# Causal attention: the value product moved between the score pairs, the row maxima gathered at the end of a step

## The edit

The step now holds scores 0 and 1, the whole value product of two steps back, scores 2 and 3, and then all ring jobs of the step. The probability buffers become three for each pair of heads. ScalarE's wait for a free probability buffer and its copy of the finished accumulator `pv` (`z_out`) move one step later accordingly; the number and kind of operations stay.

```diff
+V_LAG = 2
+PRS = V_LAG + 1
...
-        pr = [[sb(f"pr{p}{v}", [P, 2, CH]) for v in range(2)] for p in range(2)]
+        pr = [[sb(f"pr{p}{v}", [P, 2, CH]) for v in range(PRS)] for p in range(2)]
...
+        def probs(n3, s):
+
+            return (n3 * NS + s) % PRS
...
-                            if h == 0 and (has_prev or s >= 2):
-                                act.wait_ge(pv_done, NS * n + s - 1)
+                            if h == 0 and (has_prev or s >= PRS):
+                                act.wait_ge(pv_done, NS * n + s - PRS + 1)
...
-                        if s == FIRST[c] and c > 0:
+                        if s == FIRST[c] + V_LAG - 1 and c > 0:
                             z_out(n, c - 1, has_next)
-                        if s == 0 and has_prev:
+                        if s == V_LAG - 1 and has_prev:
                             z_out(n - 1, CB - 1, True)
...
-                        for part in range(3):
-                            if part < 2:
-                                scores(n, u, s, 2 * part)
-                                scores(n, u, s, 2 * part + 1)
-                            elif s > 0:
-                                values(n, r, u, s - 1)
-                            elif has_prev:
-                                values(n - 1, r if u else r - 1, (u + 2) % 3, NS - 1)
-                            for job in jobs[(part * len(jobs) + 2) // 3:((part + 1) * len(jobs) + 2) // 3]:
-                                ring_job(job, base, k, n, None if job[0] == "z" else (u + job[2]) % 3)
-                                k += 1
+                        for part in range(2):
+                            scores(n, u, s, 2 * part)
+                            scores(n, u, s, 2 * part + 1)
+                            if part == 0 and s >= V_LAG:
+                                values(n, r, u, s - V_LAG)
+                            elif part == 0 and has_prev:
+                                values(n - 1, r if u else r - 1, (u + 2) % 3, NS + s - V_LAG)
+                        for job in jobs:
+                            ring_job(job, base, k, n, None if job[0] == "z" else (u + job[2]) % 3)
+                            k += 1
...
-                values(QUADS - 1, (QUADS - 1) // 3, (QUADS - 1) % 3, NS - 1)
+                for s in range(NS - V_LAG, NS):
+                    values(QUADS - 1, (QUADS - 1) // 3, (QUADS - 1) % 3, s)
```

More of the change, by code:

```diff
@@ L693, in group @@
                             pool_alone.wait_ge(exp_done, GH * (NS * n + s) + 2 * p + 2)
-                            tile = pr[p][s % 2][:, :, q0:q0 + P]
+                            tile = pr[p][probs(u, s)][:, :, q0:q0 + P]
                             nc.gpsimd.affine_select(out=tile, in_=tile, compare_op=ALU.is_ge, fill=0.0, base=0,
@@ L720, in group @@
                             act.wait_ge(sc_ready, GH * (NS * n + s) + h + 1)
-                            if h == 0 and (has_prev or s >= 2):
-                                act.wait_ge(pv_done, NS * n + s - 1)
-                            nc.scalar.activation(pr[h // 2][s % 2][:, h % 2, q0:], sc[bank(u, s, h)][:, q0:], ACT.Exp).then_inc(exp_done, 1)
-                        if s == FIRST[c] and c > 0:
+                            if h == 0 and (has_prev or s >= PRS):
+                                act.wait_ge(pv_done, NS * n + s - PRS + 1)
+                            nc.scalar.activation(pr[h // 2][probs(u, s)][:, h % 2, q0:], sc[bank(u, s, h)][:, q0:], ACT.Exp).then_inc(exp_done, 1)
+                        if s == FIRST[c] + V_LAG - 1 and c > 0:
                             z_out(n, c - 1, has_next)
-                        if s == 0 and has_prev:
+                        if s == V_LAG - 1 and has_prev:
                             z_out(n - 1, CB - 1, True)
@@ L781, in values @@
                     for h in range(GH):
-                        ins = pe.matmul(pv[VROWS * h:VROWS * h + VW, q0:], vq[u][:, j, h], pr[h // 2][s % 2][:, h % 2, q0:],
+                        ins = pe.matmul(pv[VROWS * h:VROWS * h + VW, q0:], vq[u][:, j, h], pr[h // 2][probs(u, s)][:, h % 2, q0:],
                                         start=s == FIRST[c], stop=s + 1 == FIRST[c + 1])
```

## The program it belongs to

```python
Q = (xn @ WQ + bQ)  # and K, V; 16 heads of DH = 16 columns
scores = jnp.einsum('bhqd,bhkd->bhqk', Q, K) / scale
scores = jnp.where(causal, scores, jnp.float32(-100000.0))
A = jax.nn.softmax(scores, axis=-1)
Z = jnp.einsum('bhqk,bhkd->bhqd', A, V)
out = jnp.einsum('bhsd,de->bse', Z, WO) + jnp.float32(h) * bO
```

## The kernel as it stood

| | before |
|---|---|
| time, median of 3 runs | 2477.41 us (2475.45 to 2480.3) |
| the profiled execution | 2475.76 us, span 2474.1 us |
| TensorE matmul busy | 2311.9 us, 93% |
| VectorE busy | 1672.8 us, 68% |
| ScalarE busy | 1404.7 us, 57% |
| GpSimd busy | 418.6 us, 17% |
| exponentials (L723), 2560 | 1181.6 us busy |
| masked maxima (L840), 1024 | 901.8 us busy |
| maxima matmuls (L746) | 733.1 us busy |
| score matmuls (L766) | 751.9 us busy |
| value matmuls (L783) | 581.4 us busy |

### One profiled run, no edit

How to read it: one execution, slowest core, us unless ns; L and a number is a source line. 1 busy time by engine, 2 the same in 40 slices (tenths; PEclk the granted TensorE clock), 3 DMA queues, 4 the chain that set the end, 5 groups by cost and what they waited for, 6 DMA issues and landing times. The chain is left out here.

```text
span 2474.1 us, 77247 instructions
## 1 busy us (share of the span) xinstructions
PE 2311.9 (93%) x29024; PEld 1078.4 (44%) x29024; DVE 1672.8 (68%) x3383; ACT 1404.7 (57%) x2950; POOL 418.6 (17%) x835
## 2 busy tenths in 40 slices
PE   7995599999999999999999999999999899999999
PEld 4552133343333434334333343443433366656566
DVE  5775688888878888888888888889895111111111
ACT  4442067777767777677776777777778611111110
POOL 4551411110111101111011110111101310303000
PEclk9997599999999999999999999999999999999999
DMA  6889511212212222122121211222100221212111
GB/s 197 266 262 201 93 37 46 44 43 42 49 43 43 47 41 49 41 43 49 38 49 42 47 47 39 49 45 45 30 8 9 90 86 37 84 67 68 68 68 34
DMA packets 110873, 166.08 MB, mean 67 GB/s; under 512 B 14450, under 2 KB 90628, under 8 KB 110532
## 3 DMA queue, kind: packets, MB, share of 16 engines
q1 hardware_dynamic: 107780, 156.18, 24.5%
q0 software_dynamic: 1248, 4.28, 0.5%
q10 hardware_dynamic: 1504, 0.92, 0.1%
HBM read 100.90 MB, written 60.29 MB: 65 GB/s over the span
## 5 line engine op out<-in xcount | busy, mean ns | idle before, releaser
L723 ACT ACTIVATE pr<-sc 128x512 f32<-128x512 f32 (+3 forms) x2560 | 1181.6, 542 | 505.5 <-PE sc L766 498.8
L840 DVE CUSTOM_DVE_ANT_0 ring<-ring,mask 128x640 f32<-128x640 f32 (+7 forms) x1024 | 901.8, 909 | 96.8 <-PE ring L746 82.2
L746 PE MATMUL ring<-ks,qs 96*32 96x512 bf16 (+3 forms) x11008 | 733.1, 345 | 71.5 <-DVE mx L840 30.7
L766 PE MATMUL sc<-qs,ks 99*32 99x512 bf16 (+3 forms) x10240 | 751.9, 351 | 36.7 <-ACT pr L723 19.6
L783 PE MATMUL pv<-pr,vq 128*17 128x512 f32 (+3 forms) x5120 | 581.4, 530 | 11.1 <-POOL pr L696 11.1
L838 DVE TENSOR_REDUCE mx<-ring 128x1 f32<-128x896 f32 (+4 forms) x512 | 489.2, 955 | 81.1 <-PE ring L746 70.8
L766 PEld LDWEIGHTS sc<-qs,ks 99*32 99x32 bf16 x10240 | 260.0, 95 | 518.3 <-ACT pr L723 341.5
L696 POOL TENSOR_SCALAR_AFFINE_SELECT pr<-pr 128x256 f32<-128x256 f32 x512 | 208.3, 407 | 1429.0 <-ACT pr L723 1426.1
L746 PEld LDWEIGHTS ring<-ks,qs 96*32 96x32 bf16 x11008 | 251.1, 96 | 437.1 <-DVE mx L840 183.1
L1050 DVE TENSOR_TENSOR y<-ps_y,x_res 128x256 f32<-128x256 f32 x64 | 27.2, 425 | 438.8 <-PE ps_y L1005 438.8
L967 ACT ACTIVATE g<-ps_h,b1c 128x512 f32<-128x512 f32 x128 | 88.2, 689 | 389.0 <-PE ps_h L984 389.0
(11 more groups left out here) (64 smaller groups left out, 854.8 us busy)
## 6 DMA issues: line engine op xcount, KB each, us to landing
qk_scr<-parts SPq DMA_DIRECT2D x64, 384.0 KB, 4.8
qs<-qk_scr SPq DMA_DIRECT2D x96, 256.0 KB, 4.0
ks<-qk_scr SPq DMA_DIRECT2D x96, 256.0 KB, 4.1
v_scr<-vp SPq DMA_DIRECT2D x64, 136.0 KB, 3.2
vq<-v_scr SPq DMA_DIRECT2D x16, 544.0 KB, 3.6
x_in<-in_x SPq DMA_DIRECT2D x16, 512.0 KB, 4.0
xnT_scr<-xnT SPq DMA_DIRECT2D x16, 512.0 KB, 2.8
zn_scr<-zn SPq DMA_DIRECT2D x64, 128.0 KB, 1.8
```

The lines of the kernel that those rows point to most:

```text
L723: nc.scalar.activation(pr[h // 2][s % 2][:, h % 2, q0:], sc[bank(u, s, h)][:, q0:], ACT.Exp).then_inc(exp_done, 1)
L746: ins = pe.matmul(pair[q:q + COLS, at + k1:at + k1 + w], qs[of][0:KROWS, h, t * P + q:t * P + q + COLS], ks[of][0:KROWS, h, k0 + k1:k0 + k ...
L766: ins = pe.matmul(sc[bank(u, s, h)][k:k + COLS, q0:], ks[u][:, h, j * P + k:j * P + k + COLS], qs[u][:, h, c * CH + q0:(c + 1) * CH], star ...
L840: ins = nc.vector.tensor_tensor_reduce(out=piece, in0=piece, in1=mask[:, MW - keys:MW], scale=1.0, scalar=NEG, op0=ALU.add, op1=ALU.max, a ...
```

## On the chip

Change in run time: +7.2%.

The changed kernel takes 2654.92 us (2653.06 to 2658.04, 4 runs), beside 2476.43 us for the kernel before on the same chip (2474.7 to 2480.3, 4 runs): ratio 1.0721, 95% interval 1.0706 to 1.0735. It is 178.5 us slower.

A forecast was written before the change was run, and what follows sets the result against it. The prediction took TensorE to set the pace in attention, busy 383.65 of 400 us. It summed 2477 + 190 + 20 - 40, damped a little to 2630 us, 8 in 10 between 2530 and 2715.

The forecast's parts named there:

- The price of the third: Ring uses at a step's end: third maximum starts about 1.55 us after the first instead of 0.56, 1.0 us TensorE idle.
- The net cost: Step with three maxima, net of the removed score wait: about +0.85 us, to 3.6 us.
- How many: Of 40 steps in a group, 14 full ones with three maxima, 190 us; turn or z jobs add some 20 us.
- The gain: Fourth score's wait for its bank should vanish; the other 26 steps gain about 0.1 us each, 40 us in all.
- Nothing given back later: VectorE drains its two waiting pieces in the step's other 1.9 us, then idles too, so no loss is recovered.
- The copy of the accumulator: First value product of a chunk stands nearer to the copy that frees its accumulator: 0 to 15 us.
- the damping: Sum lowered a little, to 2630 us, because VectorE may still hold older pieces in the steps before too.
- The strongest way to the other side: Third maximum seldom waits, big maxima coming two to a step, and the score wait goes everywhere: about 2405 us.

## Afterwards

### Why the prediction was right

The forecast was 2630 us, 2530 to 2715, slower at 0.87; measured are 2654.92 us.

- The main cause of the loss, stated outright: the change puts all maxima of a step in a row at its end, the ring has two pairs of banks, and the third maximum must wait for VectorE's end of the first while everything behind it in TensorE's stream waits along. TensorE's idle time ahead of ring matmuls rose from 71.5 to 244.6 us, 173 of the 178.5 us lost. With the jobs back in thirds and the moved value product kept it was 54.2 us; with the row put into the kernel before, and the value product left where it was, 210.5 us. And with VectorE reducing only 128 columns of each piece in both kernels, the new order cost 72 us in place of 178, 62 of them still idle time ahead of ring matmuls.
- The price of the third. The forecast built it from one step: 0.45 us matmuls, 0.16 us to VectorE's start, 0.82 us of reduction, 0.06 us to the next weights, so 1.55 us from first to third start, 1.0 us of idle. In the changed kernel a third started 1.78 us after the first, whose piece was a masked one of 768 columns, with 1.02 us of idle. The Trainium skill, "VectorE: DVE Perf Modes", section on the TRN2 errata, gives 120 + N cycles at 0.96 GHz for an operation from PSUM to SBUF; for 768 columns that makes an estimate of 925 ns. In this trace the plain maximum of 768 columns takes 0.96 us, a little above it; the masked one, which also writes its piece back into PSUM, takes 0.97 us.
- The net cost was put at +0.85 us for a step with three ring uses: measured are +0.77 us for the steps of three and +1.02 for those of four, +0.82 on the mean of the 15.
- How many: of the 40 steps of a group 14 were estimated; there are 15. Their loss was put at 190 + 20 = 210 us; it is 196 us.
- The gain: 0.1 us for each of the 26 other steps, 40 us in all; measured are 0.07 us for each of 25, 30 us. The removed wait for the score bank was rightly held small against its records of 195.9 us in 1000, since most of it was covered by matmuls still streaming. But it was to vanish, and it fell by a third only, to 124.1 us; ahead of the score matmuls themselves ScalarE ended 5.1 us of idle time in place of 19.6 in the whole kernel.
- Nothing given back later: no run shows otherwise. In the step read from the trace, VectorE had stood idle for 1.22 us when the first of its maxima came.
- The copy of the accumulator was put at 0 to 15 us. In the changed kernel it cost nothing that the page shows: TensorE idled 11.5 us ahead of value matmuls, 11.1 before. With the row of jobs spread out and the value product still moved it idled 36.2 us there, 12.4 of it for that copy, so the term is real once nothing else holds TensorE.
- The step that missed is the damping. The terms summed to 2647 us, 2647 to 2662 with the 0 to 15 us for the accumulator's copy; I took the sum down to 2630 for VectorE's older pieces in the kernel before. Measured are 2654.92 us. The damping had no row behind it, and none was seen: each of the 15 steps got longer, by 0.30 to 1.34 us, and their cost was 196 of the 210 us.
- What the prediction didn't say, and the runs showed: the change is two moves that hold each other up. In the kernel before, the ring jobs stand between the pairs of scores and hide most of the wait for ScalarE. Gathered at the end without a moved value product they left four scores in a row, TensorE idled 193.4 us ahead of scores (36.7 before), and the kernel took 2864.9 us. The value product between the pairs keeps that from happening; with it there remains the cost of the row of jobs, less the small gain of the other steps.
- The strongest way to the other side (the third seldom waits) fails on the count: 15 of 40 steps have a third, and each pays.
- Left open: TensorE's idle time that the profile puts down to "issue" ahead of scores is 16.3 us after and 8.7 us before. It is some 8 us more in each kernel with the moved value product, and none of the runs takes it apart. The medians by steps, which give 166 of the 178.5 us, leave such rare stops out.

### What to carry to other kernels

With a ring of two buffers between two in-order engines, read the distance in the producer's stream from a job to the second next: it has to be longer than matmuls + hand-over + the consumer's whole operation + release (here 1.5 to 2.0 us from one start to the next, by the width of the piece). Total busy time doesn't tell: VectorE was busy only 88% of the stretch before, and the kernel still lost 7%. And work that seems to sit arbitrarily between two others may be what hides a wait there; before gathering it elsewhere, count what then stands in a row against the buffers that it shares.

### What the runs showed of the hardware

- The weight-load records overstate waits. In the kernel before they show 602 waits for ScalarE in 1000 us, 0.33 us each, 195.9 us in all; the score matmuls themselves show 28 waits and 8.7 us in the same stretch.
- The reduction's fixed part is large: 128 columns take 305 ns masked and 291 ns plain (the changed kernel with short reductions), 1024 columns 1.23 us, and reading the accumulator adds 0.14 us to each masked piece. The line through 128 and 1024 columns leaves 0.17 us at no column at all, so each more piece, cut finer to ease the ring, would cost VectorE about 0.17 us, and 0.31 us if it is masked (an estimate from these rows; no run cut them finer).
- A wait of TensorE doesn't show as idle time alone. With all jobs at the end of the old order, idle time ahead of ring matmuls and of scores rose by 296 us and the time by 390 us, while the busy time of the same matmuls rose from 2311.9 to 2392.8 us; why it rose, no run shows.
